# Layer 1 of a four-layer gated network on one core: where the last batch's slot scatters are issued

## The edit

The two calls that issue the last batch's 16 scatters leave the tail of GpSimd's program in the attention's block. The same 16 indirect DMAs, from the same buffers and onto the same semaphore, now stand at the head of GpSimd's program in the experts' block. The wait for the slot numbers and the small GpSimd instruction that went with them fall away, since the block's end stands between.

```diff
@@ attention_stage, GpSimd's program @@
                 route["rows_free"](pool, BATCH // 2 - 1, 1)
                 route["rstd"](pool, BATCH - 1)
                 route["scatter"](pool, BATCH - 2, 0, 1)
-                route["scatter"](pool, BATCH - 1, 1, 0)
-                route["scatter"](pool, BATCH - 1, 1, 1)
 
@@ routed_experts, GpSimd's program @@
                             dram[f"y_sums{b % 2}"], bass.IndirectOffsetOnAxis(token[b][:, 0:1], 0), y[b % 2][:, :], None,
                             bounds_check=TOKENS - 1, oob_is_err=False, compute_op=ALU.add
                         ).then_inc(S["gathered"][b % 2], 16)
+                    for t in range(QT):
+                        for k in range(K):
+                            nc.gpsimd.indirect_dma_start(
+                                dram["x_slots"], bass.IndirectOffsetOnAxis(keep["slot_of"][1][:, t, k:k + 1], 0),
+                                keep["rows"][1][:, t, :], None, bounds_check=E * CAP - 1, oob_is_err=False
+                            ).then_inc(S["scattered"][1], 16)
                     by_groups(pool, run)
                     for par in range(2):
                         pool.wait_ge(S["gathered"][par], 16 * E // 2)
```

## The program it belongs to

```python
def _moe_forward(x, router_w, w_gate, w_up, w_down, ws_gate_up, ws_down):
    # E, K, F, C = 64, 8, 192, 128
    probs = softmax(x @ router_w.T)
    topk_w, topk_ids = jax.lax.top_k(probs, K)
    topk_w = topk_w / jnp.sum(topk_w, axis=-1, keepdims=True)
    flat_e, flat_w = topk_ids.reshape(-1), topk_w.reshape(-1)
    tok = jnp.arange(N) // K
    onehot = flat_e[:, None] == jnp.arange(E)[None, :]
    pos = jnp.cumsum(onehot, axis=0)[jnp.arange(N), flat_e] - 1
    valid = pos < C
    idx = jnp.where(valid, flat_e * C + pos, E * C)
    x_buf = jnp.zeros((E * C + 1, x.shape[1]), x.dtype).at[idx].set(x[tok])
    xb = x_buf[:E * C].reshape(E, C, -1)
    h = silu(einsum('ecd,edf->ecf', xb, w_gate)) * einsum('ecd,edf->ecf', xb, w_up)
    y = jnp.einsum('ecf,efd->ecd', h, w_down).reshape(E * C, -1)
    contrib = y[jnp.where(valid, idx, 0)] * (flat_w * valid)[:, None]
    routed = jax.ops.segment_sum(contrib, tok, num_segments=T)
    gu = x @ ws_gate_up
    return routed + silu(gu[:, :SF]) * gu[:, SF:] @ ws_down

x = x + tanh(g_ffn[1]) * L1_ffn(layernorm(x), ...)
```

## Where the time went without the edit

| | |
|---|---|
| time, median of 3 runs | 5386.8 us (5382.93 to 5397.16) |
| profiled execution, its own time | 5399.06 us |
| its span | 5397.3 us |
| mean granted clock of TensorE | 0.882 |
| busy: TensorE, VectorE, ScalarE, GpSimd | 76%, 56%, 38%, 23% |
| the 256 scatters into `x_slots` | 252.5 us of GpSimd, 986 ns each |

### One profiled run, no edit

One profiled execution on the slowest core, in us unless ns is written; L12 is line 12 of the kernel. 1 busy time (PEld: TensorE's weight loads), 2 busy tenths in 40 slices (PEclk: granted clock), 3 DMA queues, 4 the chain that ended last, 5 costly groups with the idle time before them and its releaser, 6 DMA issues. The chain is left out here.

```text
span 5397.3 us, 85858 instructions
## 1 busy us (share of the span) xinstructions
PE 4114.4 (76%) x24924; PEld 2849.2 (53%) x24925; DVE 3037.0 (56%) x8759; ACT 2048.4 (38%) x4694; POOL 1224.2 (23%) x1617
## 2 busy tenths in 40 slices
PE   5777388835963999999879467779889999967606
PEld 3554255523742766666568445545556666643205
DVE  5665577732443676667633377762155556564585
ACT  3777143311211555555412124341134444432371
POOL 3443111122023123332324222321000000010151
PEclk8999688867986999999989778899999999988858
DMA  5442422131126010000039644420000000010001
GB/s 121 87 95 60 110 46 52 44 113 67 64 67 222 25 37 23 12 7 6 2 91 240 176 86 85 82 58 17 25 5 6 4 6 4 4 49 0 0 0 62
DMA packets 216380, 304.98 MB, mean 57 GB/s; under 512 B 37911, under 2 KB 173423, under 8 KB 207922
## 3 DMA queue, kind: packets, MB, share of 16 engines
q1 hardware_dynamic: 178098, 256.49, 18.3%
q0 software_dynamic: 27648, 36.18, 2.9%
q10 hardware_dynamic: 10368, 9.44, 0.5%
HBM read 190.74 MB, written 138.94 MB: 61 GB/s over the span
## 5 line engine op out<-in xcount | busy, mean ns | idle before, releaser
L1016 POOL DMA_INDIRECT x_slots<-L1fh,L1fslot_of x256 | 252.5, 986 | 78.3 <-issue 78.3
L1293 DVE TENSOR_REDUCE L3nmax<-L3score 128x1 f32<-128x512 f32 x256 | 174.2, 681 | 164.0 <-PE L3score L442 164.0
L379 ACT COPY L3pT<-L3ptp 128x512 f32<-128x512 f32 x256 | 150.0, 586 | 287.0 <-PE L3ptp L458 286.9
L1879 PE MATMUL L3fb<-L3fdownT,x 128*128 128x256 f32 x384 | 87.4, 388 | 218.0 <-DVE x L1847 217.6
L1301 ACT ACTIVATE L1prob<-L1score,L1nmax 128x256 f32<-128x256 f32 x512 | 238.7, 476 | 31.8 <-DVE L1nmax L554 18.6
L554 DVE TENSOR_REDUCE L1nmax<-L1score 128x2 f32<-128x512 f32 x256 | 174.8, 683 | 111.4 <-PE L1score L445 90.4
L2513 DVE CUSTOM_DVE_ANT_0 L0masked<-L0score,L0maskrows 128x256 f32<-128x256 f32 x512 | 192.1, 420 | 78.2 <-issue 75.3
L379 ACT COPY L1pT<-L1ptp 128x512 f32<-128x512 f32 x256 | 150.1, 586 | 204.8 <-PE L1ptp L458 195.8
L562 PE MATMUL L1work<-L1stream,L1wkv 128*128 128x256 f32 x512 | 127.3, 393 | 129.3 <-DMA L1stream<-in_ctxT 126.8
L2518 DVE TENSOR_REDUCE L2nmax<-L2score 128x2 f32<-128x512 f32 x256 | 171.8, 686 | 94.8 <-PE L2score L2706 93.9
L2628 ACT ACTIVATE L0fprobT<-L0ftscore 128x512 f32<-128x512 f32 x256 | 147.6, 603 | 170.4 <-PE L0ftscore L2723 168.8
(11 more groups left out here) (524 smaller groups left out, 11166.0 us busy)
## 6 DMA issues: line engine op xcount, KB each, us to landing
L1fwgu<-in_L1fwgu SPq DMA_DIRECT2D x64, 384.0 KB, 4.1
L0ks<-k_parts SPq DMA_DIRECT2D x96, 128.0 KB
L1fwd<-in_L1fwd SPq DMA_DIRECT2D x64, 192.0 KB, 4.3
L2ks<-k_parts SPq DMA_DIRECT2D x96, 128.0 KB
x_slots<-L1empty SPq DMA_DIRECT2D x8, 1344.0 KB, 14.8
L1fxs<-x_slots SPq DMA_DIRECT2D x64, 168.0 KB, 4.5
m_slots<-L0fnothing SPq DMA_DIRECT2D x9, 1024.0 KB, 11.2
moe0rows<-m_slots SPq DMA_DIRECT2D x72, 128.0 KB, 2.0
```

The costliest lines, as they stand in the source:

```text
L379: nc.scalar.copy(pT[p][:, :, :].rearrange("p a b -> p (a b)"), ptp[:, :]).then_inc(S["pT_copied"], 1)
L1016: nc.gpsimd.indirect_dma_start(dram["x_slots"], bass.IndirectOffsetOnAxis(slot_of[par][:, t, k:k + 1], 0), rows[par][:, t, :], None, bound ...
L1293: return nc.vector.tensor_reduce(nmax[:, p, 0:1], bank[:, :], AX.X, ALU.max, negate=True)
L1879: mm = nc.tensor.matmul(yp[q % 2][:, 0:D], oq[q % 2][:, k * P:(k + 1) * P], wT["down"][:, k, :], start=(k == 0), stop=(k == FT - 1))
```

## Forecast, written ahead of the run

The prediction took the kernel to wait at the attention's end for one queue, GpSimd's sixteen scatters. With the experts starting 21.0 us earlier and nothing lost behind, 5386.8 - 21.0 = 5365.8 us; predicted 5366 us, range 5355 to 5376.

## Measured

About level: a run takes 0.39% less time than it did.

The changed kernel takes 5371.6 us, the median of 7 runs (5364.86 to 5378.58), against 5392.6 us for 7 runs of the kernel before (5382.93 to 5403.26). The ratio is 0.9961 with an interval of 0.9947 to 0.9975: 21 us less, and 13 to 29 us less by the interval. The profiled execution took 5376.82 us, with a span of 5375.0 us, 22.3 us less than the span before.

A forecast was written before the change was run, and what follows sets the result against it.

The forecast's parts named there:

- GpSimd alone held the end of the attention's block: At the attention's end, sixteen scatters after VectorE's last slot numbers delay every engine; moving them starts the experts 21.0 us earlier.
- the same 9.9 us: Block end, semaphore clearing and next start, from last work to the experts' first weight load: 9.9 us, unchanged by the move.
- the reserve: In the experts' block, scatters' landing and slot load end about 2752, some 13 us before the first routed rows are read.
- The slow start of TensorE: At the experts' start, granted clock 0.74 as before despite the shorter wait, so nothing won or lost.
- The rival that did not happen: In the experts' block, weight loads or GpSimd's neighbours slow each scatter from 1.28 to about 3.4 us: 5387 us; within 0.3% 0.22.

## Afterwards

### Why the prediction was right, and the one term of its sum that was mis-sized

**The main cause: GpSimd alone held the end of the attention's block.** The prediction said that only the sixteen scatters stood between VectorE's last slot number and the end of the block, that all five engines wait for that end, and that what comes ahead of it delays everything behind. The timeline shows it: from the last conversion to the experts' first weight load the kernel took 31.1 us, and with the scatters moved it takes 7.4. The whole kernel became 21 us faster (ratio 0.9961, interval 0.9947 to 0.9975). The run that tells the cause from its rival kept the scatters at their new place and let GpSimd add floats for 17.8 us at the old one. It took 0.9992 of the kernel before (0.9979 to 1.0005), with the experts starting 26.8 us after the conversion. So it is the time that GpSimd held the block, and not the scatters' traffic or their landing, that cost, but for 1.1 of the 23.7 us, which are told below.

**The size.** The prediction took 21.0 us off a base of 5386.8 us and named 5366 us, with a range of 5355 to 5376; 5371.6 us was measured. The seven runs of the kernel before beside it had a median of 5392.6 us, and this shift of the base by 5.8 us is the whole distance between forecast and result. That the two medians are 21.0 us apart, as forecast, is luck: the interval goes from 13 to 29 us, and the boundary itself gave 23.7. The medians of the kernel before were 5387, 5393 and 5395 us in 3, 7 (the 3 among them) and 13 runs, and the attention alone ended up to 25 us apart in six profiles (2687.5 to 2712.7 us). A change of 21 us is seen in such totals only with several runs beside each other, and in one profile only over the stretch that it touches.

**The step that was mis-sized: "the same 9.9 us" after the last work.** The prediction carried the step from GpSimd's last end to the experts' first instruction over to the case in which VectorE ends last. It measured 7.3 us there, 2.6 less, so the boundary gave 23.7 us (31.1 us before, 7.4 after) and not 21.0. Two kernels with GpSimd additions as the last work had 8.8 us, one with a single scatter as the last 9.1, and sixteen had 9.9. So 1.5 us are there as soon as GpSimd's work is the last, and 1.1 come with scatters just issued. Why GpSimd as the last engine takes 1.5 us longer isn't shown. The Trainium skill, page "Perfetto Trace Analysis", section "DMA Instruction — SWDGE (GPSIMD)", says that such a DMA's end in the profile is the end of descriptor generation and not of the data movement; in the trace of the kernel before the scatters' own records last 0.97 us at the median, and they landed 2.1 us and more after they were issued. That leaves room for work behind the last recorded end, but the smallest part of the 2.6 us, 0.3, is what one scatter added.

**The scatters are free at their new place, and there is a limit.** The prediction put the reserve at some 13 us, with 7.1 us, the slowest slot load, as a bound for the scatters' landing and once more for the load. A kernel that held the scatters back by 41.3 us had its first routed rows read 17.7 us later, so the reserve is 23.6 us. In that kernel landing and load took 3.6 us together, from the last scatter's end at 2757.3 to the read at 2760.9, where the bounds had 14.2. The sixteen shared-expert steps pay for the reserve: they need no slots and keep TensorE busy for nearly all of the first 48.3 us.

**The slow start of TensorE gave nothing back.** The prediction expected the same slow start after the shorter pause. TensorE had 9.47 us of busy time and a granted clock of 0.74 in the same 10 us of the block, before and after. That they are so alike is partly chance. The windows from 5 to 10 us into the block (busy time and count of PE, PEld, DVE, ACT, POOL, granted clock, DMA share, GB/s), in the kernel before, the changed one, the one with additions at the old place, and the one with a single scatter left there:

```profile
2743.04:2748.04 5.00, 4.48 (x30) 3.87 (x29) 2.15 (x8) 0.38 (x1) 0.00 (x0) 0.79 1.04 278
2716.10:2721.10 5.00, 4.48 (x31) 3.87 (x30) 2.18 (x8) 0.38 (x1) 3.78 (x5) 0.79 0.99 247
2744.50:2749.50 5.00, 4.37 (x36) 3.92 (x35) 2.74 (x11) 0.38 (x1) 3.78 (x5) 1.00 0.98 245
2723.87:2728.87 5.00, 4.37 (x36) 3.92 (x35) 2.95 (x11) 0.46 (x2) 3.78 (x5) 1.00 0.95 247
```

A clock of 0.79 lies between the two levels, 1.2 and 2.4 GHz, so it rose within that window; at 1.00 it had risen before. TensorE had stood for 35.7, 12.0, 31.4 and 15.8 us before these starts, so the start doesn't go by the length of the pause. Over the five profiles in which the scatters weren't held back, the first routed rows were read 47.4 to 48.4 us after the start: the start's share in the change is at most about 1 us either way.

**The rival that did not happen.** The strongest way to no gain was that the weight loads or a neighbour of GpSimd would stretch each scatter to 3.4 us. The DMA engines were 0.78 busy from 2713 to 2723 us, and the pitch was 1.29 us against 1.28. In the whole group one of the sixteen took 1.10 us and the median 0.97:

```profile
L2146 POOL DMA_INDIRECT x_slots<-L1fh,L1fslot_of x16: 971/972/1103, 2711.9 to 2731.2; - x16
```

The Trainium skill, page "SBUF — State Buffer", section "Who interferes with whom", says that VectorE in a two-port mode, which copies and `tensor_scalar` from SBUF to SBUF can enter, and GpSimd exclude each other: whichever starts first keeps the shared ports for its whole instruction, and the other is blocked, descriptor writing included. VectorE ran a `tensor_scalar` from SBUF to SBUF (0.41 us) in each shared step beside these scatters. If it was in such a mode, a scatter could by that rule be longer by up to 0.41 us, an estimate from this duration. The trace shows 0.13 us on one of sixteen, which started at 2724.67, while a `tensor_scalar` of 2724.52 to 2724.93 ran; the scatter of 2727.36 started just after another one and took its usual 0.97. The two costliest one-source instructions of VectorE from 2711 to 2760 us (busy time in us, mean ns of one):

```profile
L2176 DVE COPY L1fxT<-L1fet 128x256 f32<-128x256 f32 x17 | 7.0, 413 | 0.2 <-PE L1fet L2059 0.2
L2168 DVE TENSOR_SCALAR L1fown<-x,L1fown_mean,L1fown_rstd 128x256 f32<-128x256 f32 x16 | 6.6, 412 | 0.6
```

The `tensor_scalar` took as long as the copy of as many values out of PSUM, so whether it was in a two-port mode at all isn't shown. Either way the scatters lost nothing that matters here.

### What to carry to other kernels

At a boundary where all engines wait, look for the engine that ends last by itself, and ask which of its work the next part needs at once. Work that is only needed later can be issued at the head of the next part, if that part begins with something long enough that doesn't need it; measure that reserve by delaying the work on purpose. Past it the block waited here for 17.7 of the 41.3 us of delay, with a slow restart of TensorE on top. Judge a gain of 0.4% by the stretch it touches in the trace and by interleaved runs, not by one total.

### What the runs showed of the hardware

- The way through the end of a block, the clearing of the semaphores and the next start took 7.3 us after VectorE as the last engine, 8.8 after GpSimd's additions, 9.1 after one scatter, and 9.9 after sixteen.
- TensorE's start in the new block doesn't go by the length of the pause before it, where the granted clock was near 0.5 already: 5 to 10 us into the block it was 0.79 after pauses of 12.0 and 35.7 us, and 1.00 after 15.8 and 31.4 us.
- After a stall of 17.3 us out of full speed (1.00) TensorE came back through windows with 0.50 and 0.67, and was busy for 3.7 us longer with the same matmuls.
- A scatter kept its pitch (1.29 us, 1.28 in the kernel before) beside weight loads that kept the DMA engines 0.78 busy.
